# Moving Gram products, hot-field fetches and the last outer products within a 16-tile recommender kernel

## The edit

- In the steady steps the third Gram group moves to before layer 1 of the MLP, and the fourth to right behind layer 1. VectorE and ScalarE take their halves in the matching order; VectorE copies the tile's first quarter after the four Gram moves instead of between them.
- The third quarter's transposes move to between the fetches of the two hot fields; VectorE does one pick, the third quarter's copy, the other pick.
- In the last step, the fourth quarter's transposes move up, to behind the first quarter of the linear products. The MLP of tile 14 moves to behind the step, between the linear products and the Grams of tile 15.

```diff
@@ PE step @@
                 contract_linear(b, before, 0, 6)
+                grams(b, before, 2)
                 if not first:
                     layer1(x)
+                grams(b, before, 3)
                 contract_linear(b, before, 6, 10)
                 transposes(t, parity, use, 0)
                 if not first:
                     layer2(x)
-                grams(b, before, 2)
                 contract_linear(b, before, 10, 14)
                 if not first:
                     layer3(x)
-                grams(b, before, 3)
                 contract_linear(b, before, 14, FH)
                 transposes(t, parity, use, 1)
                 grams_moved(b)
                 if not last:
                     spread_quotients(t + 1)
                 contract_inner(b)
-                if not last:
-                    for n in range(NH):
-                        fetch_hot(t + 1, n)
-                transposes(t, parity, use, 2)
                 if last:
+                    transposes(t, parity, use, 2)
                     contract_outer(b)
                     turn_l1(b)
-                    layer1(b)
                     contract_linear(t, parity, 0, KQ)
-                    layer2(b)
-                    contract_linear(t, parity, KQ, 2 * KQ)
-                    layer3(b)
-                    contract_linear(t, parity, 2 * KQ, 3 * KQ)
+                else:
+                    fetch_hot(t + 1, 0)
+                    transposes(t, parity, use, 2)
+                    fetch_hot(t + 1, 1)
                 transposes(t, parity, use, 3)
@@ PE after the last step @@
             t, parity = NT - 1, 1
+            layer1(t - 1)
+            contract_linear(t, parity, KQ, 2 * KQ)
+            grams(t, parity, 0)
+            grams(t, parity, 1)
+            sum_halves(t)
+            layer2(t - 1)
+            contract_linear(t, parity, 2 * KQ, 3 * KQ)
+            layer3(t - 1)
+            grams(t, parity, 2)
             contract_linear(t, parity, 3 * KQ, FH)
-            grams(t, parity, 0)
-            sum_halves(t)
-            grams(t, parity, 1)
-            grams(t, parity, 2)
             grams(t, parity, 3)
             grams_moved(t)
             contract_inner(t)
@@ DVE step @@
                 gram_lo(b, 1)
-                quarter_in(t, parity, 0)
                 gram_lo(b, 2)
                 gram_lo(b, 3)
+                quarter_in(t, parity, 0)
                 form_pairs(b)
                 quarter_in(t, parity, 1)
                 if not last:
                     mark_hot(t + 1)
                 quarter_sum(t, parity, 0)
                 quarter_sum(t, parity, 1)
-                if not last:
-                    for n in range(NH):
-                        pick_hot(t + 1, 1 - parity, n)
-                quarter_in(t, parity, 2)
                 if last:
+                    quarter_in(t, parity, 2)
                     copy_l1(b)
+                    quarter_sum(t, parity, 2)
                     bias_l1(b)
-                quarter_sum(t, parity, 2)
+                else:
+                    pick_hot(t + 1, 1 - parity, 0)
+                    quarter_in(t, parity, 2)
+                    pick_hot(t + 1, 1 - parity, 1)
+                    quarter_sum(t, parity, 2)
                 quarter_in(t, parity, 3)
                 quarter_sum(t, parity, 3)
@@ ACT step, and after the last step @@
-            def step(t, parity, first=False, last=False):
+            def step(t, parity, first=False):
                 b, x = t - 1, t - 2
                 sums_to_sbuf(b)
                 gram_hi(b, 0)
                 gram_hi(b, 1)
+                gram_hi(b, 2)
                 if not first:
                     tanh1(x)
+                gram_hi(b, 3)
+                if not first:
                     tanh2(x)
-                gram_hi(b, 2)
-                if not first:
                     store_y(x)
-                gram_hi(b, 3)
-                for j in range(NQ - 1):
+                for j in range(NQ):
                     spread_quarter(t, parity, j)
-                if last:
-                    tanh1(b)
-                    tanh2(b)
-                    store_y(b)
-                spread_quarter(t, parity, NQ - 1)
...
-            step(NT - 1, 1, last=True)
+            step(NT - 1, 1)
             t = NT - 1
+            tanh1(t - 1)
+            gram_hi(t, 0)
             sums_to_sbuf(t)
-            for g in range(NQ):
-                gram_hi(t, g)
+            tanh2(t - 1)
+            gram_hi(t, 1)
+            store_y(t - 1)
+            gram_hi(t, 2)
+            gram_hi(t, 3)
             tanh1(t)
             tanh2(t)
             store_y(t)
```

## The program it belongs to

```python
emb = tables[jnp.arange(F)[None, :], sparse]            # B, F, E
Lz = jnp.einsum('bfe,dfe->bd', emb, Wz) + bz             # linear products
inner = jnp.einsum('bie,bje->bij', emb, emb)             # Gram matrices
Lp_inner = jnp.einsum('bij,dij->bd', inner, Wpi) + bpi
s = emb.sum(axis=1)
outer = s[:, :, None] * s[:, None, :]
Lp_outer = jnp.einsum('bij,dij->bd', outer, Wpo) + bpo
L1 = Lz + Lp_inner + Lp_outer + B1
deep_x = jnp.concatenate([L1, dense], axis=1)
h = jnp.tanh(deep_x @ W1 + b1)
h = jnp.tanh(h @ W2 + b2)
out = (h @ W3 + b3)[:, 0]
```

## Baseline

| | |
|---|---|
| median of 3 runs | 732.95 us (732.27 to 733.64) |
| the profiled execution: its own time, its span | 734.79 us, 733.0 us |
| TensorE matmuls busy | 607.5 us (83%) |
| VectorE / ScalarE busy | 390.1 us (53%) / 354.2 us (48%) |
| GpSimd busy | 455.5 us (62%), idle from about the 33rd of 40 equal slices on |
| share of TensorE in the chain that ended last | 77%, VectorE 10%, ScalarE 6% |
| mean granted TensorE clock | 0.966 of full speed |

### Profiler output for the unedited kernel

The page is one execution under the profiler, slowest core; times in us unless marked ns, Lnnn a source line. Parts: engine busy times, 40 slices in busy tenths (PEclk is TensorE's granted clock), DMA queues, the critical chain, the costliest instruction groups (busy, mean ns, idle before and its releaser), DMA issues.

```text
span 733.0 us, 10481 instructions
## 1 busy us (share of the span) xinstructions
PE 607.5 (83%) x3666; PEld 461.3 (63%) x3666; DVE 390.1 (53%) x896; ACT 354.2 (48%) x900; POOL 455.5 (62%) x486
## 2 busy tenths in 40 slices
PE   0103598989899998989898998989898998989967
PEld 0001476767586776767685867767585867767755
DVE  2354573746646564645656474746556475646170
ACT  0565362645445553635454554636444555636360
POOL 5777777777777777777777677576757677000000
PEclk9999799999999999999999999999999999999978
DMA  8943363636363453636363543636363543303030
GB/s 269 396 52 27 30 86 26 91 27 90 26 84 32 42 73 30 86 27 89 26 90 26 59 52 29 80 27 85 26 83 26 65 44 32 63 5 60 0 63 1
DMA packets 54825, 46.29 MB, mean 63 GB/s; under 512 B 9555, under 2 KB 46307, under 8 KB 54019
## 3 DMA queue, kind: packets, MB, share of 16 engines
q0 software_dynamic: 15424, 15.83, 26.6%
q1 hardware_dynamic: 39380, 30.21, 18.6%
HBM read 44.94 MB, written 1.06 MB: 63 GB/s over the span
## 4 chain that ended last, share of the span: by engine, by line
PE 77%; DVE 10%; ACT 6%; issue 4%; DMA 1%; POOL 1%; DVEq 0%; SPq 0%
PE ps_l L293 18%; PE ps_g L315 17%; PE ps_l L278 13%; PE ps_g L271 9%; PE ps_l L286 8%; DVE gram L421 4%; PE ps_mlp L325 3%; PE ps_t L249 3%; PE ps_mlp L322 2%; DVE linT L521 2%; ACT xg L634 2%; PE ps_s L256 1%; PE ps_g L307 1%; DVE picked L509 1%; DVE ps_g L465 1%
## 5 line engine op out<-in xcount | busy, mean ns | idle before, releaser
L233 POOL DMA_INDIRECT emb<-tables,raw x482 | 455.2, 944 | 168.9 <-issue 143.2
L634 ACT COPY xg<-linT 64x256 f32<-64x256 f32 x256 | 162.6, 635 | 180.1 <-DVE linT L521 177.5
L421 DVE COPY gram<-ps_g 32x64 f32<-32x64 f32 x512 | 138.0, 270 | 55.9 <-PE ps_g L271 49.0
L421 ACT COPY gram<-ps_g 32x64 f32<-32x64 f32 x512 | 139.3, 272 | 42.1 <-PE ps_g L271 35.6
L293 PE MATMUL ps_l<-wpo_sb,rot_pairs 128*128 128x256 f32 (+1 forms) x544 | 134.6, 407 | 0.0
L315 PE MATMUL ps_g<-hot_tab,one_hot 128*128 128x448 bf16 x630 | 123.4, 356 | 6.1 <-DVE one_hot L500 6.1
L278 PE MATMUL ps_l<-wz_sb,linT 128*128 128x256 f32 x512 | 125.2, 388 | 0.8 <-DVE linT L521 0.8
L293 PEld LDWEIGHTS ps_l<-wpo_sb,rot_pairs 128*128 128x128 f32 (+1 forms) x544 | 108.9, 205 | 21.3 <-issue 5.3
L249 PE MATMUL ps_t<-id_sb,emb 128*128 128x128 f32 x256 | 42.0, 290 | 84.8 <-DVE linT L521 55.5
L315 PEld LDWEIGHTS ps_g<-hot_tab,one_hot 128*128 128x128 bf16 x630 | 61.7, 99 | 65.0 <-DVE one_hot L500 8.9
L278 PEld LDWEIGHTS ps_l<-wz_sb,linT 128*128 128x128 f32 x512 | 92.9, 191 | 15.3 <-DVE linT L521 1.0
(11 more groups left out here) (50 smaller groups left out, 274.7 us busy)
## 6 DMA issues: line engine op xcount, KB each, us to landing
rot_pairs<-s_scratch SPq DMA_DIRECT2D x16, 544.0 KB
rot_pairs<-s_scratch SPq DMA_DIRECT2D x16, 512.0 KB
emb<-tables,raw POOLq DMA_INDIRECT x482, 3.4
hot_raw<-hot_t SPq DMA_DIRECT2D x2, 1568.0 KB, 10.6
wpo_sb<-wpo_a SPq DMA_DIRECT2D x1, 2176.0 KB, 26.0
rot_pairs<-wpo_b SPq DMA_DIRECT2D x1, 2176.0 KB, 31.6
wz_sb<-wz_t SPq DMA_DIRECT2D x1, 2048.0 KB, 18.0
wpi_sb<-wpi_t SPq DMA_DIRECT2D x1, 1024.0 KB, 20.6
```

Source lines behind the costliest of these rows:

```text
L233: nc.gpsimd.indirect_dma_start(out=emb[:, parity, c, :], out_offset=None, in_=rows, in_offset=bass.IndirectOffsetOnAxis(ap=row_of[:, t * F ...
L421: last = copy(dst, src)
L634: last = nc.scalar.copy(xg[g * E:(g + 1) * E, parity, :, f0:f0 + KQ], src.rearrange("p k b -> p b k"))
```

## Expected

TensorE was taken to set the pace, busy about 37 of 40 us per steady step. 733 less 40.4 for its waits and 6.5 at the end gave 686 us; the forecast was 685, between 677 and 699.

## Timing with the edit

Change in run time: -9.1%.

The changed kernel takes 666.51 us (median of 4 runs, 666.12 to 666.62) against 732.76 us (732.27 to 733.64) of the kernel before on the same chip: a ratio of 0.9094 (95% interval 0.9078 to 0.911), 66.2 us less. The forecast was 685 us, between 677 and 699.

A forecast was written before the change was run, and what follows sets the result against it.

The forecast's parts named there:

- TensorE's two pauses: Steady steps, before the fourth transposes and the next tile's quotients: removing these waits saves 26.9 + 11.3 + 2.2 = 40.4 us.
- The slow outer products: Outer products now and then take 9.22 us, the last ones 7.70; fewer pauses could spare some, counted as 2 us.
- small new waits: Waits the new order may add, put at about the 2 us that faster outer products could spare.
- The end: Last tile: fourth transposes near 689 instead of 695.76, outer products near 709.5 instead of 716.30, about 6.5 us saved.
- The margin of 1.3 us: After the second fetch, VectorE's pick, two sums and copy finish only about 1.3 us before the sum of the halves.
- The strongest rival: VectorE's shifted order makes TensorE wait over 3 us more per step than saved, near 740 us; slower overall given 0.03.

## Review

### Why the prediction was wrong

The forecast was 685 us, between 677 and 699: 733 us less 40.4 for two pauses of TensorE in each step and 6.5 at the end. The direction, the two pauses and the new order of the end were right; the size was too small, and the measured 666.5 us lie outside the range.

- **TensorE's two pauses, counted as 40.4 us by their recorded idle time: right in kind, too small.** All of them went, and no new wait replaced them: in the steady part of the changed kernel TensorE is busy for 480.00 of 480.00 us (110 to 590 us). But the term was the idle time of the records. A pause of 1.93 us delayed the next products by 2.14 us, and one of 0.99 us by 1.25 (from the second transposes to the inner products went 346.85 to 348.98 = 2.13 us before, 321.72 to 322.60 = 0.88 after). The 13 steps from the first group of outer products to that of the last step became 57.1 us shorter, of which 38.6 are recorded idle time, and about 6 are this loss around the pauses (13 times 0.21 and 0.26 us).
- **The slow outer products, counted as 2 us and set against small new waits, so at nothing in the sum: this is the step that failed most.** Before, 7 of 14 groups of outer products took 8.85 to 9.34 us instead of 7.54, because the granted clock fell to 0.50 (1.2 GHz) soon after the pause of 1.93 us. They cost 11.5 us in 13 steps (103.8 against 92.3 us busy); in four steps the transposes ahead of them were slow too (0.72 to 1.02 us instead of 0.66), under 1 us in all. The prediction saw one group of 9.22 us and did not ask what stood ahead of it, nor how many of the 14 were slow.
- **The end, forecast as 6.5 us by a new order: right, with a part that was not counted.** The last fourth transposes start 2.00 us behind the turn (which transposes the finished sums of tile 14 for the MLP), forecast about 2.3. The outer products of the last tile start 7.6 us earlier relative to the turn. With the end changed alone they start 6.5 us earlier, and the kernel took 7.2 us less; the other 1.0 us goes with the clock, for the inner products right ahead of them took 5.27 us before, 5.38 with the end alone and 3.69 in the changed kernel. The slow clock was thus in the end as well, and the forecast did not see it. The whole tail behind the last step's first outer products is 8.8 us shorter; 1.2 us of that are the last step's own pause ahead of its inner products.
- **The margin of 1.3 us for VectorE behind the second fetch held.** The sum of the halves waits for nothing in any steady step; in one of them VectorE was done at 305.05 us, 1.0 us before TensorE began it.
- **The strongest rival, VectorE's shifted order delaying pair products or hot marks by over 3 us in each step, did not happen.** TensorE waited for neither in the steady part.

The main cause of the measured 66.2 us is the third quarter's copy, which no longer stands behind both hot picks: with the third transposes and their copy moved alone, the kernel took 693.9 us against 734.8, 40.9 us less. Its 14 pauses of 2.14 us make 30.0 us of that, and the other 10.9 are about the 11.5 us that the slow clock had cost. The Gram groups moved alone gave 17.0 us, and the end alone 7.2.

That the long pause brings the clock down, and not the idle time of a whole step, was tried in three ways. With the pause at the quotients taken away and the one of 1.93 us left, 8 of 14 groups of outer products were still slow. With a pause of about 1.9 us set at the quotients and none ahead of the outer products, the outer products were all fast, and 8 of 14 groups of inner products behind that pause were slow (4.91 to 5.14 us against 3.46). With the long pause shortened to about 1.0 us and the one of 1 us at the quotients kept, the outer products ran at 380 ns each against 412, and the kernel took 710.1 us against 735.9. That it must be one unbroken pause is not shown: in the tail of that last kernel the clock fell to 0.50 behind two pauses of 0.52 and 0.70 us with 0.44 us of work between them.

Not settled: why only about half of the equal pauses of 1.93 us are followed by the slow clock, and which ones; with the steady steps unchanged and only the end in the new order it was 6 of 14. And the kernel with the shortened pause needs 86.9 us from the last step's outer products to the end, where the kernel before needs 83.4; the granted clock there was 0.84 on average from 653 to 695 us. Nothing was run to tell why, and the profiled execution was the slowest of its four (713.14 us, the others 708.47 to 711.23).

### What to carry to other kernels

In this kernel a pause of the engine that sets the pace was worth more than its idle time in the profile: look at how long the work right behind it takes, and count the slow groups over all steps before you price it. Here one copy out of a single buffer, ordered behind work that it didn't need, cost 1.93 us a step in the records and 2.9 us in fact (40.9 us over 14 steps). If a pause cannot be removed, shortening it may still give back the clock: a copy moved by 0.92 us in each step was worth 25.8 us.

### What the hardware showed that was not expected

- The granted clock fell to 0.50 for some 3 us behind a pause of only 1.93 us, in 7 of 14 steps; behind the pauses of 0.98 to 1.14 us at the quotients in none. One slow stretch cost 1.3 to 1.8 us, nearly as much as the pause itself.
- Two pauses of 1 us, over 13 us apart in a step, with as much idle time in sum, did not bring it down. Two of 0.52 and 0.70 us, 0.44 us of work apart, did so in the tail of that kernel, and not in the tail of the kernel before, which has the same two (at 686.47 and 687.61 us).
- The two pauses worked out above cost 0.21 and 0.26 us beyond the idle time recorded for them.
